# Delta rule: the order in which SyncE's queue issues M's bounce, the loads and D's bounce

## The diff under test

`follow` issues M's bounce first, then the loads, those of the second part now for the group at hand (they were issued at the end of the group before), then the first part's loads, and D's bounce last. The loads of v's second part, gate and output weight for the first group leave the prologue, so `wo` is zeroed for the first use.

```diff
@@ -854,36 +854,29 @@
 
                 g = h * B + i
                 ends = h == H - 1 if isinstance(h, int) else False
-                nh, ni = h + (i + 3) // B, (i + 3) % B
-                vh_h, vh_i = h + (i + 1) // B, (i + 1) % B
                 bounce_m(g + 1, par)
-                rotation_for(g + 3, nh, ni, 0, skip=ends and i >= 1)
+                rotation_for(g + 2, h + (i + 2) // B, (i + 2) % B, 1, skip=ends and i >= 2)
+                hold(rd, g * (CB - 1))
+                load_v(h, i, 1)
+                hold(ogd, g + 1)
+                load_gate(h, i)
+                hold(yp, g + 1)
+                load_wo(h)
+                rotation_for(g + 3, h + (i + 3) // B, (i + 3) % B, 0, skip=ends and i >= 1)
                 if not (ends and i == B - 1):
                     hold(rd, g * (CB - 1) + CB // 2 - 1)
-                    load_v(vh_h, vh_i, 0)
+                    load_v(h + (i + 1) // B, (i + 1) % B, 0)
                 bounce_d(g + 1, False)
-                rotation_for(g + 3, nh, ni, 1, skip=ends and i >= 1)
-                if not (ends and i == B - 1):
-                    hold(rd, g * (CB - 1) + CB - 1)
-                    load_v(vh_h, vh_i, 1)
-                    hold(ogd, g + 2)
-                    load_gate(vh_h, vh_i)
-                    hold(yp, g + 2)
-                    load_wo(vh_h)
 
             hold(zeroed, 2)
             for part in range(2):
                 load_rotation(0, 0, part, True)
-            for part in range(2):
-                load_v(0, 0, part)
-            load_gate(0, 0)
-            load_wo(0)
-            for part in range(2):
-                rotation_for(1, 0, 1, part)
+            load_v(0, 0, 0)
+            rotation_for(1, 0, 1, 0)
             bounce_m(0, None)
+            rotation_for(1, 0, 1, 1)
             rotation_for(2, 0, 2, 0)
             bounce_d(0, True)
-            rotation_for(2, 0, 2, 1)
             with sp.Fori(0, H - 1) as h:
                 for i in range(B):
                     follow(h, i, (i + 1) % 2)
@@ -1177,6 +1170,7 @@
 
             G.memset(dd[:, :, :, :, :].rearrange("p c u w t -> p (c u w t)"), 0.0).then_inc(zeroed, 1)
             G.memset(qlog[:, :, :, :].rearrange("p c u t -> p (c u t)"), 0.0).then_inc(zeroed, 1)
+            G.memset(wo[:, :], 0.0)
             G.memset(og[:, :], 0.0).then_inc(ready0, 1)
             pool.wait_ge(ready0, 2)
             for n in range(FIRST, 0):
```

## The program it belongs to

```python
qr = _l2norm(_rotary(q, cos, sin)) * scale
kr = _l2norm(_rotary(k, cos, sin))
...
def step(S, inp):
    q_t, k_t, v_t, b_g, b_beta = inp
    S = S * jnp.exp(b_g)[..., None, None]
    kv = jnp.einsum('mbhk,mbhkv->mbhv', k_t, S)
    dv = (v_t[None] - kv) * b_beta[..., None]
    S = S + k_t[..., :, None] * dv[..., None, :]
    o_t = jnp.einsum('mbhk,mbhkv->mbhv', q_t, S)
    return (S, o_t)
...
o = jnp.einsum('tmbhv,hm->bthv', ys, mode_w)
gate = jax.nn.sigmoid((x @ Wg).reshape(B, T, H, DV))
o = o * gate
return o.reshape(B, T, H * DV) @ Wo
```

## The kernel as it stood

| what | value |
|---|---|
| time, median of 3 runs | 3302.84 us (3296.97 to 3312.03) |
| profiled execution | 3301.69 us, span 3299.9 us, mean granted clock of TensorE 0.907 |
| TensorE matmul busy | 2533.4 us (77%) |
| VectorE busy | 1800.7 us (55%) |
| ScalarE busy | 1107.7 us (34%) |
| GpSimd busy | 1610.7 us (49%) |
| DMA, 16 engines, queue q1 / q10 | 20.6% / 3.1% of their span |

### Profiler output for the unedited kernel

One profiled execution on the slowest core, in us unless ns is written; L12 is line 12 of the kernel. 1 busy time (PEld: TensorE's weight loads), 2 busy tenths in 40 slices (PEclk: granted clock), 3 DMA queues, 4 the chain that ended last, 5 costly groups with the idle time before them and its releaser, 6 DMA issues. The chain is left out here.

```text
span 3299.9 us, 115209 instructions
## 1 busy us (share of the span) xinstructions
PE 2533.4 (77%) x42835; PEld 2123.3 (64%) x42835; DVE 1800.7 (55%) x4528; ACT 1107.7 (34%) x3771; POOL 1610.7 (49%) x1718
## 2 busy tenths in 40 slices
PE   4834788888888888888888888888622389889997
PEld 3313778777777777777777787787511268755554
DVE  5632556555555565665665565665666546633333
ACT  2732333333333333333333333333221246522222
POOL 0208767666666676676776676676500025400000
PEclk7965999999999999999999999999856699989999
DMA  1383332342242233233233233222100000000000
GB/s 48 146 219 72 58 78 51 56 83 46 57 78 57 50 68 72 52 68 70 49 70 71 52 63 72 57 44 42 34 0 0 14 1 0 20 10 10 19 19 13
DMA packets 565614, 172.45 MB, mean 52 GB/s; under 512 B 479392, under 2 KB 540480, under 8 KB 564544
## 3 DMA queue, kind: packets, MB, share of 16 engines
q1 hardware_dynamic: 425664, 156.43, 20.6%
q10 hardware_dynamic: 139392, 8.67, 3.1%
HBM read 107.83 MB, written 57.15 MB: 50 GB/s over the span
## 5 line engine op out<-in xcount | busy, mean ns | idle before, releaser
L1145 POOL TENSOR_TENSOR t<-qk,tab 128x512 f32<-128x512 f32 x544 | 678.5, 1268 | 7.9 <-DMA qk<-qk_d 7.9
L1152 POOL TENSOR_TENSOR kq<-t 128x512 f32<-128x512 f32 x272 | 345.1, 1269 | 163.3 <-PE bank L950 131.5
L1064 ACT ACTIVATE u<-bank,modew 128x64 f32<-128x64 f32 x1024 | 238.1, 314 | 516.3 <-DVE u L1220 413.7
L915 PE MATMUL bank<-s,qt 64*64 64x64 f32 x8224 | 360.5, 223 | 60.2 <-issue 45.4
L915 PEld LDWEIGHTS bank<-s,qt 64*64 64x64 f32 x8224 | 304.7, 136 | 99.0 <-issue 77.7
L950 PE MATMUL bank<-kq 64*64 64x128 f32 x4336 | 329.9, 292 | 30.3 <-issue 15.7
L1056 ACT ACTIVATE kt<-bank 128x256 f32<-128x256 f32 x256 | 98.2, 384 | 631.4 <-DVE bank L1200 562.8
L1074 ACT ACTIVATE dk<-bank,lnb 128x64 f32<-128x64 f32 x1088 | 254.2, 325 | 153.4 <-PE bank L998 81.7
L950 PEld LDWEIGHTS bank<-kq 64*64 64x64 f32 x4336 | 272.3, 147 | 40.0 <-issue 39.5
L915 PE MATMUL bank<-dd,ma 64*64 64x64 f32 x4112 | 187.6, 229 | 142.6 <-DVE inv L1224 78.9
L1164 POOL TENSOR_TENSOR qg<-kq,dq 128x256 f32<-128x256 f32 x271 | 196.6, 726 | 167.9 <-ACT dq L1077 67.1
(11 more groups left out here) (350 smaller groups left out, 5434.6 us busy)
## 6 DMA issues: line engine op xcount, KB each, us to landing
d_img<-xblk SPq DMA_DIRECT2D x33, 512.0 KB, 2.6
tab<-tab_d SPq DMA_DIRECT2D x128, 128.0 KB, 3.0
qk<-qk_d SPq DMA_DIRECT2D x128, 128.0 KB, 2.7
qk<-qk_d SPq DMA_DIRECT2D x256, 64.0 KB, 2.3
dd<-d_img SPq DMA_DIRECT2D x396, 32.0 KB, 2.6
tab_d<-proj_tab SPq DMA_DIRECT2D x32, 384.0 KB, 6.5
mblk<-m_img SPq DMA_DIRECT2D x33, 256.0 KB, 2.7
qk_d<-proj_qn SPq DMA_DIRECT2D x32, 256.0 KB, 2.0
```

Source lines behind the costliest of these rows:

```text
L915: last = mm(out[rows, i * C:(i + 1) * C], lhsT[rows, i, :], rhs[rows, i, :], start=start, stop=stop)
L1064: last = A(u[:, i, :], w_p[:, i * C:(i + 1) * C], ACT.Copy, scale=s.modew[:, bass.ds(head, 1), i:i + 1].rearrange("p o u -> p (o u)"))
L1145: last = TTT(dst[:, :, :, :], qk[:, :, part, t].unsqueeze(2).broadcast_to([P, 2, U, C]), tab[:, part, :, t].unsqueeze(1).broadcast_to([P, ...
L1152: TTT(kq[:, slot:q + 1:q - slot, :, :], t1[:, :, :, :], t2[:, :, :, :], ALU.add).then_inc(rotd, 1)
```

## On the chip

The kernel now needs 2.6% less time.

The kernel took 3219.11 us (median of 4 runs, 3212.55 to 3222.91) against 3304.07 us for the kernel before (4 runs): the ratio is 0.974, with a 95% interval of 0.9713 to 0.9768. That is about 85 us less, where 60 us were forecast.

What follows compares the result with a forecast made beforehand. The prediction took M's trip through DRAM at each group's change, holding VectorE and then TensorE, as the bound. Saving 1.9 us in 32 groups gave 3302.84 - 60 = 3243 us, 3205 to 3285 in 8 cases of 10.

Steps and rivals of the forecast that it cites:

- VectorE's wait for `mblk`: At each group's change: VectorE idles 3.7 us for M's return from DRAM, holding TensorE 2.8 us on the path.
- SyncE's queue was busy issuing loads: In the group shown, M was complete at 1054.4 us, but SyncE, issuing loads, began its half only at 1059.09.
- two thirds of TensorE's wait of 2.8 us: At each group's change: 1.9 us of TensorE's wait for the inverse is saved, 60 us in 32 groups.
- takes most of a mean wait of 3.7 us, but not all of the long ones: VectorE's wait for M's blocks: their earlier arrival clears the shown group's wait, but not all waits, 8.0 us at worst.
- a lead of 3.3 us: In the group shown: M's halves leave at about 1055, mblk leaves near 1060.0 and comes in 3.3 us earlier.
- 89 us, the most that the change can bring: TensorE's 2.8 us wait behind the inverse, on the path in each of 32 groups: the ceiling of the saving.
- the later loads to be hidden: Second half's rotation, v, gate and weight loads leave some 11 us later; first readers come half a group on.
- The strongest way to a slower time: Head changes: later table loads hold up GpSimd's rotation or D's bounce 3.5 us a group, about 3325 us; slower 0.05.
- The added memset: The one memset that the change adds runs once; no time was put on it.

## Afterwards

### Why the prediction was right, and where it was short

The main cause of the 85 us is that SyncE's half of M leaves 0.10 us after M is complete, where it left 6.81 us after it in the mean: VectorE no longer waits for M to come back from DRAM, and TensorE no longer waits for VectorE.

**What bounds the kernel at the change.** The prediction said that VectorE's wait for `mblk` (M's blocks, back from DRAM), 3.7 us a group between 500 and 2100 us, holds TensorE for 2.8 us a group, and that this lies on the path. Right. With the new order both waits vanished (112.4 us to 3.0 for VectorE, 78.9 us to none for TensorE), and a group went from 62.80 to 60.04 us. What shows this to be the main cause is the kernel with the new order in which M alone was sent late again: it took 3299.1 us, ratio 1.002 to the kernel before, and its VectorE waited 119.2 us for `mblk`.

**Why M was late.** The prediction said that SyncE's queue was busy issuing loads when M was complete. Right: SyncE's half of M left 6.81 us after M was complete in the mean, and in only 1.00 us of that did the queue stand waiting, for the product that TensorE must do before the output weight can be overwritten. What it stood behind is mainly v's second part, gate and weight: with these three behind M and rotation's loads still ahead of it the kernel took 3210.8 us (ratio 0.9752), no different from the full change (0.974), and with the two weight loads alone put behind M 3233.4 us against 3294.1 (0.9824). With rotation's loads alone put behind M it took 3251.2 us (0.9875). In that last kernel the queue was not mainly busy issuing: 3.43 us of a lag of 5.75 was SyncE waiting for the same product, with M ready behind it. The Trainium skill, page "DMA: Bandwidth & Descriptors", section "Anatomy of one DMA — SWDGE (gpsimd) path", says that "any semaphore wait happens on the issuing sequencer before dispatch". The trace agrees for SyncE's queue: in that kernel nothing left SyncE from 1026.62 to 1031.28 us, though M was ready from 1028.17.

**The term that was mis-sized.** The prediction took two thirds of TensorE's wait of 2.8 us, 1.9 us a group, 60 us. Measured were 2.76 us a group, 88 us from the first substitution to the last and 85 us in the medians. The step that failed is that M's earlier start "takes most of a mean wait of 3.7 us, but not all of the long ones". It worked out a lead of 3.3 us from one group and set it against the waits of all. That group was in the fourth place of the loop, where SyncE's half of M was least late: 4.62 us, against 6.17, 6.39 and 10.04 us in the other three. Long waits were long because M was later there, and M's early start removes that lateness whatever its size. `mblk` was issued 4.64 us earlier in the mean (11.17 to 6.53 us after M is complete). Landing 2.7 us later it is there at 9.2 us in the mean, before VectorE's earliest use at 9.77. So every wait of the loop went, not two thirds. In the fourth place itself the lead was smaller than worked out, 2.6 us (9.03 to 6.45), since ScalarE's half landed 6.44 us after M was complete in the mean and not 5.6; the wait there had been 1.89 us, so it was enough.

**What the time was made of.** From the first substitution to the last, TensorE's idle time fell by 63 us (2009.7 - 1679.2 = 330.5 us before, 1921.3 - 1653.5 = 267.9 after), and its busy time by 26 us. So the forecast of 60 us, taken as idle time, was nearly met, and that is luck: 78.9 us of wait vanished and not 60, and some of it came back as short idle times of TensorE that no wait explains, for instance before the state's products 18.1 to 29.7 us and before the Gram products 15.7 to 28.3. The 26 us of busy time were in no term of the prediction; they are the clock, told below. With M alone sent late again both came back: 328.6 us idle and 1692.8 us busy. That the two make up nearly the "89 us, the most that the change can bring" is chance too, since that ceiling had counted TensorE's waits alone.

**What the change adds.** The prediction expected the later loads to be hidden, and they were: GpSimd waited 7.8 us for q and k, once, as before (7.9), and TensorE's wait for D, the results of the substitution on their way back from DRAM, was 52.8 us (58.5 before). The strongest way to a slower time, the tables' loads late at head changes so that the rotation or D waits, did not show in these waits. The added memset brought no time that can be seen.

### What to carry to other kernels

In a queue that issues in program order, place a transfer by when its source is ready and when its reader needs it: one load that waits for a later event holds up all behind it, even when the queue looks only half busy. Such a wait can be hidden behind other issues (1.0 us of the lag in the kernel before) and come out once those are moved (3.4 us). Before costing such a move, measure the lag from "data ready" to "issued" over every place of the loop body, not in one group; the mildest place under-sells the change. Once the transfer arrives before its reader, further lead is worth nothing: with the rotation loads left ahead of M, SyncE's half left 1.52 us late in the mean instead of 0.10, and the time was the same within the intervals.

### What the runs showed of the hardware

A wait of TensorE at this place often costs more than its own length. These are busy times of each engine in stretches of 3 us around the start of the substitution, and behind them the granted clock, the share of DMA and GB/s. First the kernel with M held back, where VectorE waits until 1062.90 us and TensorE, behind it, until 1063.80 (its row of the timeline first):

```profile
1063.80 0.68 PE L909 MATMUL bank<-dd,ma 64*64 64x64 f32 x16 [2.46 <-DVE inv L1219]
...
1056.00:1059.00 3.00, 3.00 (x83) 2.80 (x79) 2.20 (x6) 1.44 (x7) 2.84 (x3) 1.00 0.32 30
1059.00:1062.00 3.00, 2.34 (x54) 1.93 (x49) 0.64 (x2) 0.89 (x5) 2.57 (x5) 1.00 0.35 73
1062.00:1065.00 3.00, 1.20 (x30) 1.24 (x32) 1.92 (x9) 0.00 (x0) 1.84 (x2) 1.00 0.54 164
1065.00:1068.00 3.00, 1.86 (x28) 1.40 (x26) 1.77 (x4) 1.09 (x5) 1.27 (x1) 0.51 0.31 76
1068.00:1071.00 3.00, 3.00 (x46) 2.61 (x44) 0.86 (x3) 0.88 (x6) 0.00 (x0) 0.50 0.48 134
```

And the kernel after, where the substitution starts at 1029.06 us without a wait:

```profile
1023.00:1026.00 3.00, 2.66 (x62) 2.47 (x57) 1.89 (x5) 1.54 (x7) 1.71 (x2) 1.00 0.28 25
1026.00:1029.00 3.00, 3.00 (x86) 2.81 (x86) 2.20 (x6) 1.63 (x9) 2.75 (x3) 1.00 0.59 153
1029.00:1032.00 3.00, 3.00 (x74) 2.84 (x70) 2.29 (x10) 0.58 (x3) 2.96 (x4) 1.00 0.43 121
```

With M held back TensorE stood idle for 2.46 us before 1063.80; from 1065 us on it runs at 0.50, the lower of its two levels (1.2 instead of 2.4 GHz), and does 46 matmuls in 3 us of busy time where it did 83 before the wait. Not every wait had this after it. Looking from 3 us ahead of the start of the substitution to 6 us behind it, the lower level was there in 15 of 32 groups in before, in 26 of 32 with M held back and in 1 of 32 in after; the mean granted clock of these stretches was 0.89, 0.84 and 0.996.

From the first substitution to the last the clock was 0.95 in before and 0.97 in after. By the granted clock in the trace, TensorE was busy at the lower level for 165.5 us in before and for 113.0 in after. Counting work at half the clock as taking twice the time, the clock gave back (165.5 - 113.0) / 2 = 26 us, and that is the whole fall of TensorE's busy time for the same matmuls (1679.2 to 1653.5 us). The Trainium skill, page "TensorE: Matmul & The Clock Gate", section "HAM oscillation — how this bites in real kernels", describes this pattern: a wait for a DMA sends the clock to half, and the next piece of work starts slow. The trace agrees in the group shown, with 0.51 and 0.50 in the two stretches from 1065 us on, though the page's kernel had it after every wait and this one had not. The clock was not changed by itself in any run here, so that the 26 us of clock follow from the 63 us of idle time is read from the traces and not tried.
